# Waiting for the first third of the embedding table before the last third is issued

### What does this kernel compute?

```python
patches = x.reshape(B, C, nph, 16, npw, 16).transpose(0, 2, 4, 1, 3, 5).reshape(B, 36, 768)
h = concat([cls_tok, concat([cls, patches @ W.T + b], 1) + pos_embed], 1)   # 16 x 38 x 256
h = h + diff_attn(layernorm(h), ...) @ Wo
h = h + linear(layernorm(h)) + pooled @ disha
h = h + causal_attn(layernorm(h), 16 heads)
h = h + layernorm(moe_top1(layernorm(h)) + ..., gamma, beta)
```

### What was edited?

The wait for the first third moves from behind the third transfer to ahead of it. Only the first two thirds are issued at once; the last third is issued when the first has landed, and the constants and all that follow come behind it. Nothing else changes.

```diff
             for i in range(TOK_LOADS):
                 c = slice(i * PC // TOK_LOADS, (i + 1) * PC // TOK_LOADS)
+                if i == 2:
+                    sp.wait_ge(d_embed[0], 16)
                 sp.dma_start(embed_sb[:, c], embed[:, c]).then_inc(d_embed[i], 16)
-            sp.wait_ge(d_embed[0], 16)
             sp.dma_start(const_sb[:], const).then_inc(d_const, 16)
```

### What did one profiled run look like?

The page is one execution under the profiler, slowest core; times in us unless marked ns, Lnnn a source line. Parts: engine busy times, 40 slices in busy tenths (PEclk is TensorE's granted clock), DMA queues, the critical chain, the costliest instruction groups (busy, mean ns, idle before and its releaser), DMA issues.

```text
span 61.2 us, 1222 instructions; the slowest of 8 cores (60.6 to 61.2 us)
## 1 busy us (share of the span) xinstructions
PE 54.7 (89%) x466; PEld 46.7 (76%) x466; DVE 27.2 (44%) x96; ACT 22.6 (37%) x64; POOL 12.7 (21%) x37
## 2 busy tenths in 40 slices
PE   4999699799999799999999999999999999999400
PEld 2776347589896677889878869999999999999300
DVE  1000004949969624166979743689511511000650
ACT  2600000469179463337918233902610110132900
POOL 6920008539308960000004000300000000000000
PEclk9999999999999999999999999999999999999999
DMA  0799799999889999999851000000000000000001
GB/s 0 202 265 214 247 310 348 351 283 274 257 297 332 321 370 370 354 305 354 305 220 50 0 0 0 0 0 0 11 0 0 0 0 0 0 0 0 0 0 54
DMA packets 2549, 9.32 MB, mean 152 GB/s; under 512 B 452, under 2 KB 880, under 8 KB 1776
## 3 DMA queue, kind: packets, MB, share of 16 engines
q1 hardware_dynamic: 2480, 9.19, 47.2%
q10 hardware_dynamic: 64, 0.06, 0.3%
HBM read 9.17 MB, written 0.08 MB: 151 GB/s over the span
## 4 chain that ended last, share of the span: by engine, by line
PE 67%; DVE 14%; DMA 10%; ACT 2%; issue 2%; SPq 1%; DVEq 0%; ACTq 0%
PE psum L609 20%; DMA embed_sb<-in_embed 10%; PE psum L309 8%; PE psum L576 5%; PE psum L300 4%; PE psum L340 3%; PE psum L550 3%; PE psum L463 3%; PE psum L318 3%; PE psum L405 3%; DVE prod L834 2%; DVE psum L836 2%; PE psum L325 2%; PE psum L360 2%; PE psum L505 1%
## 5 line engine op out<-in xcount | busy, mean ns | idle before, releaser
L609 PE MATMUL psum<-wide,w_sb 128*128 128x128 f32 (+1 forms) x112 | 14.6, 270 | 0.0
L609 PEld LDWEIGHTS psum<-wide,w_sb 128*128 128x128 f32 x112 | 14.0, 192 | 0.0
L300 PE MATMUL psum<-still 128*128 128x256 bf16 x50 | 8.9, 332 | 0.9 <-POOL still L1041 0.9
L300 PEld LDWEIGHTS psum<-still 128*128 128x128 bf16 x50 | 5.8, 121 | 2.5 <-POOL still L1041 0.9
L576 PE MATMUL psum<-wo_sb,wide 128*76 128x128 f32 x32 | 5.9, 274 | 0.0
L801 DVE BATCH_NORM_STATS2 stats<-psum 76x6 f32<-76x256 f32 x1 | 0.4, 429 | 8.9 <-PE psum L340 8.9
L340 PE MATMUL psum<-embed_sb 128*76 128x256 f32 x12 | 3.8, 445 | 0.5 <-DMA embed_sb<-in_embed 0.5
L755 ACT ACTIVATE wide<-up_b 128x76 f32<-128x76 f32 x6 | 1.5, 263 | 7.0 <-DVE up_b L984 7.0
L984 DVE TENSOR_TENSOR up_b<-psum,b_tok 128x76 f32<-128x76 f32 x5 | 1.2, 237 | 6.4 <-PE psum L609 6.1
L666 ACT ACTIVATE hc0T<-psum 128x76 f32<-128x76 f32 x2 | 0.4, 234 | 8.9 <-PE psum L351 8.9
L309 PE MATMUL psum<-wide,wl_sb 128*128 128x128 f32 x24 | 3.6, 284 | 0.0
(11 more groups left out here) (198 smaller groups left out, 101.3 us busy)
## 6 DMA issues: line engine op xcount, KB each, us to landing
w_sb<-in_w SPq DMA_DIRECT2D x4, 1024.0 KB, 19.6
wl_sb<-in_wl SPq DMA_DIRECT2D x1, 1024.0 KB, 10.8
wo_sb<-in_wo SPq DMA_DIRECT2D x1, 1024.0 KB, 15.5
embed_sb<-in_embed SPq DMA_DIRECT2D x3, 332.0 KB, 6.0
wqkv_sb<-in_wqkv SPq DMA_DIRECT2D x3, 256.0 KB, 5.4
w_sb<-in_w SPq DMA_DIRECT2D x1, 640.0 KB, 7.4
const_sb<-in_const SPq DMA_DIRECT2D x1, 217.5 KB, 5.3
out<-y SPq DMA_DIRECT2D x1, 80.0 KB, 1.7
```

Of the source, the lines that this page charges most:

```text
L300: mm(o, still[:, :].to_broadcast([P, P]), still[:, :].to_broadcast([P, WARM]), start=not started, stop=not started, skip_group_check=True)
L609: last = mm(o[:, 0:n], w1_sb[:, f, c * NX + e, :], xm[:, e, c, 0:n], start=(k == 0), stop=(k == NX * EC - 1), skip_group_check=True)
```

### How long did it take before?

| quantity | before |
|---|---|
| median of three runs | 63.19 us |
| profiled execution, its own time | 62.95 us |
| span in the profile, slowest core | 61.2 us |
| TensorE busy | 54.7 us (89%) |
| VectorE / ScalarE / GpSimd busy | 27.2 / 22.6 / 12.7 us |
| embedding table on the chain that ended last | 10% |

### Did it help?

New time over old: 1.0336, so slower.

The kernel after the change takes 65.2 us (median of six runs, 64.99 to 65.7) against 63.03 us before; the ratio is 1.0336, with a 95% interval of 1.0294 to 1.0379. The prediction was 63.0 us. All ratios here leave out executions in a slow state (over 1.5% above the fastest of their kernel, or with one die longer at a lower clock), so a median of all runs can lie above what its ratio says.

The account below looks back on a forecast made before the run. TensorE's chain through the token projection was taken as the bound. Up to 0.46 us won on the second third, against a possibly late last third, summed to -0.46 to +0.2 us, likeliest -0.2; forecast 63.0 us, range 62.5 to 63.9.

Parts of the forecast that it names:

- The second third lands before it is wanted, at most 0.46 us to win: Token projection: with one transfer fewer beside it, the second third may land before 6.75 us, ending TensorE's 0.46 us wait.
- The last third lands at 7.7 to 8.6 us and costs next to nothing: Token projection: the last third, issued about 4.0 us, lands at 7.7 to 8.6; up to 8.88 its delay costs nothing.
- the opposite case that the prediction named: Token projection: last third takes 6.0 to 6.4 us, TensorE waits 1.3 us longer; kernel 64.5 us; slower by over 1%: 0.20.
- The constants and query weights have room; a delay of up to a microsecond fits: Loads behind the table: constants and query weights, landing near 9.3 and 9.8 us, are wanted only at 11.1 and 11.8.
- no later load makes TensorE pause: Behind the token projection: everything follows without a TensorE pause that a later load ends; no size given.

### Why was the prediction wrong?

The main cause of the 3.4% is a load that the prediction did not look at: the 640 KB of attention output weights, which ScalarE waits for in the middle of the first attention. The change made it land 0.97 us later in the mean (13.92 to 14.89 us) while the work ahead of it became earlier on five of the eight cores; on the slowest core ScalarE's wait, in order ahead of the softmax's exponential, came onto the chain, TensorE idled behind it, and its clock was halved for several microseconds. With that wait alone taken away the changed kernel ran at 1.0053 times the kernel before (1.0003 to 1.0103), in place of 1.0336; the median of all its ten executions was 1.4% above the kernel before. With the wait for the last third alone taken away it stayed at 1.0343. That the halved clock comes from the wait is read from the traces; no run kept the wait and took away the clock alone.

- *The second third lands before it is wanted, at most 0.46 us to win.* Right in kind, small in size. It landed at 4.94 to 6.17 us, where it had been 6.59 to 7.16, and on four cores the first transposes behind the layer norm came at 9.61 to 10.19 us in place of 10.65 to 11.10. The 0.46 us was one core's wait; two others had waited 1.01.
- *The last third lands at 7.7 to 8.6 us and costs next to nothing.* It landed at 7.27 to 8.21 on five cores, and at 8.79, 9.73 and 10.87 on the others. On those five it was as forecast or sooner, but the time is that of the slowest of eight. (The kernel before began on it at 8.81 us, where the prediction read 8.88; that changes little.) The core at 10.87 idled 3.04 us and ended at 63.3 us, so the opposite case that the prediction named (last third near 10.2, 64.5 us) did occur on one core. It is the likely second cause: with the other wait out of the way, taking this one out too goes from 1.0053 to 0.9972, two intervals that just overlap, and from 63.87 to 63.24 us in the medians of ten executions.
- *The constants and query weights have room; a delay of up to a microsecond fits.* This is the step that failed. The list of later loads stopped one short, and that no later load makes TensorE pause, true of the kernel before, was carried over to the changed one. The load behind the query, key and value weights, the 640 KB one, had 1.39 us of room on the core that came out slowest, and lost 2.78: the front came 0.98 us earlier, the load 1.80 us later. A front that gets faster uses up the slack of every load behind it.
- *Nothing was put down for the clock.* On that core the wait itself made the stage behind it 0.56 us later than before and the half clock cost 1.80 us more. In the kernel before the change, making the 640 KB load late (2.5 us in the mean, by half of the next load issued ahead of it) gave 68.36 to 72.53 us, with several cores below full clock in each of five executions. So a late 640 KB load makes a loss without the change to the table's loads; why that loss is so much larger than the change's own is open.

Why the load came later is shown in part. The SyncE queue had only two transfers to work on while it waited: 0.16 MB fewer had moved by 6 us, and 0.20 MB fewer by 14. The mean of the load's 16 parts landed when 2.80 to 2.81 MB had moved, before and after alike. Putting the constants into the gap brought most of that mean back (12.87 us before, 13.62 after, 13.12 with the constants there) but not the last part, and it made the last third land at 9.52 to 11.43 us; that kernel took 1.0527 times the time of before. It also undid the later issue of the load, 0.3 us in the mean, which no run tells from the gap. Holding the last third back did harm in both ways tried, with the gap left empty and with the constants in it. What holds up the last of the 16 parts stays open.

### What carries over to other kernels?

When loads are put back in a queue, follow every load behind them to the wait that it ends, on every engine; ask of each how early the work ahead of it will now be, as well as how late the load. On eight cores the slowest decides, so a landing needs its spread over the cores: four of eight cores ended below 60.7 us here, and the kernel lost 3.4%. A wait of a microsecond is to be priced with the half clock that can follow it, as well as by its own length.

### What did the runs show of the hardware?

A transfer is done when its slowest part is. On the core with the latest last third 15 of the 16 parts had landed by 9.14 us and the last at 10.87; each later load there, up to the 640 KB one, also had its last part 0.9 to 2.2 us behind the fifteenth (14.27 and 16.44 for that one). The Trainium skill, page "DMA: Bandwidth & Descriptors", section "Why a DMA increments its semaphore by 16 and not by 1", states that only the full count of 16 means that all data has landed; the trace agrees: TensorE's products with that third start at 10.92 us.

The clock did not fall after every long wait: TensorE idled 3.04 us on that core (7.9 to 10.9 us) and kept its full clock, and it fell to half behind 1.2 us without work on the slowest core (16.2 to 17.4 us). In the kernel before with the 640 KB load made late, one core waited 1.47 us at that same place and kept its full clock. In the run without the wait for the 640 KB load, a wait of 2.28 us for the last third was followed by the half clock: ten warm-up matmuls took 2.34 us, against 1.28. What tells these cases apart was not tried.
